# Attention of a graph network: bfloat16 message parts, float32 query products, shared wait registers, listed blocks

## The edit

The queries stay in float32 (before: three bfloat16 parts per block, written by POOL). The product of one-hot and queries is five float32 products instead of fifteen bfloat16 ones. A message is split into three bfloat16 parts, by two copies on ACT and two subtractions on DVE, and summed by five bfloat16 products 192 wide, one group later; DVE then adds the three parts and adds the sum to the nodes. The zeroing product per group goes. Waits that have one register value in common share it, blocks and rows are read from lists that DVE makes once, and destination ids are loaded for three and two groups at a time.

```diff
-                    for s in range(SPLIT):
-                        mm = nc.tensor.matmul(to[:, k * D:(k + 1) * D], turned[:, k, :], block_rows[:, s * D:(s + 1) * D],
-                                              start=False, stop=False)
+                    mm = nc.tensor.matmul(to[:, k * D:(k + 1) * D], turned[:, k, :], block_rows, start=False, stop=False)
...
-                pe.wait_ge(p.hot_c, g + 1)
-                nc.tensor.matmul(ps_query[u][:, 0:K * D], ones16[:], zeros16[:], start=True, stop=False)
+                pe.wait_ge(p.hot_c, g + (PREPARED + 1))
...
-                        of = (u - 1) % SLOTS
-                        pe.wait_ge(p.message, g + SLOTS)
-                        sum_messages(ps_node[(u + QUERIES) % SLOTS], hot32[:, of], message[:, of])
+                        of = (u - 2) % SLOTS
+                        pe.wait_ge(p.parted, g + QUERIED)
+                        queries_follow = not (last and u + QUERIES >= SLOTS)
+                        sum_messages(ps_node[(u + QUERIES) % SLOTS], hot[:, of], message_parts[:, of], last=not queries_follow)
...
+            def split_message(p, u, g):
+
+                act.wait_ge(p.message, g + SLOTS)
+                hold(act)
+                nc.scalar.copy(message_parts[:, u, :, 0:D], message[:, u]).then_inc(p.high, 1)
+                act.wait_ge(p.rest, g + QUERIED + 1)
+                hold(act)
+                nc.scalar.copy(message_parts[:, u, :, D:2 * D], message[:, u]).then_inc(p.middle, 1)
...
                     nc.scalar.activation(weight, clipped[:], ACT.Exp).then_inc(p.weight, 1)
+                    split_message(p, (u - 1) % SLOTS, g)
...
-                nc.scalar.activation(apart, ids, ACT.Square, bias=opposite[:, bass.ds(b, 1)]).then_inc(done, 1)
+                nc.scalar.activation(into, ids.rearrange("n (e k) -> n k e", k=K), ACT.Square, bias=opposite[:, bass.ds(b, 1)]).then_inc(done, 1)
                 act.wait_ge(done, count)
-                nc.scalar.activation(into, apart.rearrange("n (e k) -> n k e", k=K), ACT.Relu, bias=unit[:], scale=-1.0).then_inc(ready, 1)
+                nc.scalar.activation(into, into, ACT.Relu, bias=unit[:], scale=-1.0).then_inc(ready, 1)
...
+            def join_sums(into, sums):
+                return v.tensor_reduce(into, sums.rearrange("p (s f) -> p f s", s=SPLIT), AX, ALU.add)
...
+            def rest_of_message(u, g):
+
+                dve.wait_ge(p.high, g + QUERIED + 1)
+                v.tensor_tensor(message[:, u], message[:, u], message_parts[:, u, :, 0:D], ALU.subtract).then_inc(p.rest, 1)
+
+            def low_part(u, g):
+
+                dve.wait_ge(p.middle, g + QUERIED + 1)
+                v.tensor_tensor(message_parts[:, u, :, 2 * D:], message[:, u], message_parts[:, u, :, D:2 * D], ALU.subtract).then_inc(p.parted, 1)
...
-                    score_edges(s, u, g)
-                    if not (last and u + 1 == SLOTS):
-                        one_hot(g + 1, block_at(words[u + QUERIES + 2][1]), hot32[:, (u + 1) % SLOTS])
-
-                    dve.wait_ge(x.added, words[u + QUERIES][0] + 1)
-                    add_sums(words[u][1], ps_node[u])
+                    score_edges(u, g)
+                    one_hot(g, block_at(blocks[u]), hot[:, u])
                     weigh(u, g)
-                    extra_sums(words[u + QUERIES], g - 1)
+                    rest_of_message((u - 1) % SLOTS, g)
+                    join_sums(joined, ps_node[u]).then_inc(p.joined, 1)
+                    low_part((u - 1) % SLOTS, g)
+
+                    dve.wait_ge(p.joined, g + QUERIED + 1)
+                    add_sums(rows_of[u], joined)
+                    extra_sums(words[u], g - 1)
...
+    pauses = [i * RING * K // PAUSES for i in range(PAUSES)]
...
-                            if phase == 2 and at % 2 == 0:
-                                pool.wait_ge(p.query, T * RING + (at + QUERIED))
...
                             for k in range(K):
+                                if phase == 2 and at * K + k in pauses:
+                                    pool.wait_ge(p.query, T * RING + (at + QUERIED))
+                                    hold(pool)
                                 row_gather(into[:, at % SLOTS, k, 0:width], src_ids[:, at, k:k + 1], p.got[at % SLOTS])
...
-                if c > 0:
-                    split_queries(c - 1)
-            split_queries(CHUNKS - 1)
```

More of the change, by code:

```diff
@@ L47 @@
 QUERIES = 3
-QUERIED = 1
+LEAD = QUERIES + 2
+QUERIED = 5
+PAUSES = 10
+PREPARED = 1
 W = 10
@@ L184, in program @@
         after_h = node_h[:].rearrange("p b f -> p (b f)")
-        hot32 = after_h[:, 0:SLOTS * K * P].rearrange("p (u k n) -> p u k n", u=SLOTS, k=K)
-        at = SLOTS * K * P
-        hot32_x = after_h[:, at:at + K * P].rearrange("p (k n) -> p k n", k=K)
+        part = K * ROW // 2
+        message_parts = after_h[:, 0:SLOTS * part].bitcast(BF16).rearrange("p (u k f) -> p u k f", u=SLOTS, k=K)
+        at = SLOTS * part
+        hot_x = after_h[:, at:at + K * P // 2].bitcast(BF16).rearrange("p (k n) -> p k n", k=K)
+        at += K * P // 2
+        joined, joined_x = after_h[:, at:at + D], after_h[:, at + D:at + 2 * D]
+        at += 2 * D
+        hotT_x = after_h[:, at:at + K * P].rearrange("p (k n) -> p k n", k=K)
         at += K * P
[L189 to L193, removed]
+        q_block_x = after_h[:, at:at + D]
+        at += D
         edge_ids = after_h[:, at:at + SLOTS * K * P].bitcast(I32).rearrange("p (u e) -> p u e", u=SLOTS)
         at += SLOTS * K * P
[L197 to L202, removed]
+        hotT = after_h[:, at:at + SLOTS * K * P].rearrange("p (u k e) -> p u k e", u=SLOTS, k=K)
+        at += SLOTS * K * P
+        q_block = after_h[:, at:at + SLOTS * D].rearrange("p (u f) -> p u f", u=SLOTS)
+        at += SLOTS * D
+        LISTED = G + LEAD + 8
+        block_list = after_h[0:1, at:at + LISTED].bitcast(I32)
+        row_list = after_h[0:1, at + LISTED:at + 2 * LISTED].bitcast(I32)
+        assert at + 2 * LISTED <= NB * 2 * D
         squares = after_h[:, NB * D:].rearrange("p (b f) -> p b f", b=NB)
@@ L325, in program @@
         x_in = sem("x_in")
+        lists_ready = sem("lists_ready")
         w_landed = sem("w_landed")
@@ L370, in __init__ @@
                     self.ee = [sem(f"att_ee{i}") for i in range(len(PARTS))]
-                    self.ids = [sem(f"att_ids{u}") for u in range(SLOTS)]
+                    self.ids = [sem(f"att_ids{i}") for i in range(len(PARTS))]
+                    self.keyed, self.reduced = sem("att_keyed"), sem("att_reduced")
                     self.apart = sem("att_apart")
@@ L378, in __init__ @@
                     self.message = sem("att_message")
+                    self.high, self.rest, self.middle, self.parted = (sem(f"att_{n}") for n in ("high", "rest", "middle", "parted"))
+                    self.joined = sem("att_joined")
         class Stage:
@@ L400, in __init__ @@
                 self.query = sem("x_query")
-                self.hot32, self.summed, self.added = sem("x_hot32"), sem("x_summed"), sem("x_added")
+                self.hot, self.summed, self.joined, self.added = (sem(f"x_{n}") for n in ("hot", "summed", "joined", "added"))
         sum_x, sum_h, att, extra = Pass("sx"), Pass("sh"), Pass("att"), Extra()
@@ L441, in group_words, with listed, split_word, raw_words @@
             return [(w & 65535, (w >> 16) & 127, w >> 23) for w in words]
+        def listed(engine, words, turn, ahead, n, least, most):
+            _, values = nc.values_load_multi_w_load_instructions(
+                words[0:1, bass.ds(turn * SLOTS + (LEAD - ahead), n)],
+                engines=[engine], min_val=least, max_val=most,
+                skip_runtime_bounds_check_because="the lists hold blocks of nodes and the rows' places, by the table")
+            return values
+        def split_word(w):
+            return w & 65535, (w >> 16) & 127, w >> 23
+        def raw_words(engine, turn, ahead, n):
+            return listed(engine, table, turn, ahead, n, 0, 2**31 - 1)
         tiles_at = {}
@@ L546, in feed_attention, with load_ids, reload_ids @@
                 sp.wait_ge(d_kvq.stored, 16 * CHUNKS)
[L548 to L554, removed]
+                def load_ids(t, part):
+                    first, end = PARTS[part]
+                    sp.dma_start(edge_ids[:, first:end, :].rearrange("p u e -> p (u e)"),
+                                 dst[bass.ds((t * SLOTS + first) * GE, (end - first) * GE)].rearrange("(o e) -> o e", o=1).to_broadcast([P, (end - first) * GE])
+                                 ).then_inc(p.ids[part], 16)
+                def reload_ids(t, part):
+                    sp.wait_ge(p.hot_c, t * SLOTS + (PARTS[part][1] - SLOTS + 1 + PREPARED))
+                    load_ids(t, part)
                 def products(t, part):
@@ L560, in products, with turn @@
                                  ee_v[:, bass.ds(t * SLOTS + first, end - first), :]).then_inc(p.ee[part], 16)
```

(138 more changed lines are left out.)

81 lines of the change are left out of this document (39 added, 42 removed).

## What the kernel has to compute

```python
# x (12500, 64) f32; src, dst (400000,) int32, dst sorted ascending;
# dst = 12500 * uniform ** 2, so destinations are denser at low nodes
edge_index = jnp.stack([src, dst])
x = _layernorm(x + sage_two_layers(x, edge_index, ...))      # two gathers of x[src], summed by dst
# the attention, N nodes, H = 4 heads of D = 16
Qh = (x @ Wq.T + bq).reshape(n, H, D)
Kh = (x @ Wk.T + bk).reshape(n, H, D)
Vh = (x @ Wv.T + bv).reshape(n, H, D)
Ee = (edge_attr @ We.T + be).reshape(-1, H, D)
score = (Kh[src] * Qh[dst] * (1.0 / np.sqrt(D)) * Ee).sum(-1)
score = jnp.exp(jnp.clip(score, -5.0, 5.0))
msg = Vh[src] * score[..., None]
wV = jax.ops.segment_sum(msg, dst, num_segments=n)
x = _layernorm(x + wV.reshape(n, H * D))
```

## Where the time went without the edit

| what | before |
|---|---|
| time, median of 3 runs | 10424.58 us (10422.52 to 10451.33) |
| time of the profiled execution | 10432.34 us |
| its span | 10430.6 us |
| PE busy, whole span | 7134.3 us (68%) |
| DVE busy, whole span | 4951.3 us (47%) |
| ACT busy, whole span | 2825.2 us (27%) |
| POOL busy, whole span | 7749.5 us (74%) |
| from 6600 us to 10430 us: PE, DVE, ACT, POOL busy | 2343.82, 2033.70, 1882.85, 2869.66 us |
| granted TensorE clock in that stretch | 0.52 of full speed |

### Its profile

One profiled execution on the slowest core, in us unless ns is written; L12 is line 12 of the kernel. 1 busy time (PEld: TensorE's weight loads), 2 busy tenths in 40 slices (PEclk: granted clock), 3 DMA queues, 4 the chain that ended last, 5 costly groups with the idle time before them and its releaser, 6 DMA issues.

```text
span 10430.6 us, 193473 instructions
## 1 busy us (share of the span) xinstructions
PE 7134.3 (68%) x51673; PEld 6327.8 (61%) x51674; DVE 4951.3 (47%) x11919; ACT 2825.2 (27%) x4770; POOL 7749.5 (74%) x8221
## 2 busy tenths in 40 slices
PE   5777777777777777677777777555566666666665
PEld 5666666666666556566666666555555555556565
DVE  5444444444444444444444445555555555555555
ACT  1111111111111111111111113444444445555554
POOL 6777777777775777777777776777777777777776
PEclk8777777777786777777777777555555555555555
DMA  4333332332322222222222222444444444444444
GB/s 78 69 67 73 67 69 67 68 68 67 74 66 51 54 53 54 53 55 57 54 53 53 57 53 77 131 132 132 131 132 131 131 133 132 130 132 132 131 132 110
DMA packets 951491, 915.03 MB, mean 88 GB/s; under 512 B 484897, under 2 KB 740545, under 8 KB 950545
## 3 DMA queue, kind: packets, MB, share of 16 engines
q0 software_dynamic: 260000, 369.16, 16.2%
q1 hardware_dynamic: 605345, 430.43, 15.7%
q10 hardware_dynamic: 85325, 105.63, 3.0%
HBM read 789.35 MB, written 115.24 MB: 87 GB/s over the span
## 4 chain that ended last, share of the span: by engine, by line
POOL 47%; issue 23%; PE 16%; DMA 6%; DVE 4%; POOLq 1%; DVEq 1%; ACT 1%; SPq 0%; ACTq 0%
POOL kv L633 47%; PE ps_sum L731 3%; DMA kv<-in_x,src_ids 2%; PE ps_q L731 2%; PE ps_kv L764 2%; DMA kv<-kv_rows,src_ids 2%; DMA kv<-h_rows,src_ids 2%; PE ps_hot L731 2%; PE ps_e L748 1%; PE ps_kv L773 1%; PE ps_hot L936 1%; PE ps_t L740 1%; PE ps_q L782 1%; POOLq L421 1%; DVE ps_t L1550 0%
## 5 line engine op out<-in xcount | busy, mean ns | idle before, releaser
L633 POOL DMA_INDIRECT kv<-kv_rows,src_ids x3125 | 2948.8, 944 | 953.1 <-issue 927.8
L633 POOL DMA_INDIRECT kv<-h_rows,src_ids x2500 | 2361.4, 945 | 847.4 <-issue 822.1
L633 POOL DMA_INDIRECT kv<-in_x,src_ids x2500 | 2360.4, 944 | 788.6 <-issue 746.6
L731 PE MATMUL ps_sum<-kv,hot 128*128 128x65 f32 x5000 | 895.9, 344 | 769.1 <-DMA kv<-h_rows,src_ids 311.8
L731 PEld LDWEIGHTS ps_sum<-kv,hot 128*128 128x128 f32 x5000 | 852.3, 260 | 836.9 <-issue 836.1
L731 PE MATMUL ps_q<-kv,message 128*128 128x65 f32 x5000 | 765.7, 309 | 415.4 <-DMA kv<-h_rows,src_ids 221.9
L1099 ACT ACTIVATE node_h<-node_h,unit 128x640 bf16<-128x640 f32 x722 | 1040.9, 1442 | 23.6
L731 PEld LDWEIGHTS ps_q<-kv,message 128*128 128x128 f32 x5000 | 730.4, 227 | 489.2 <-issue 486.0
L936 PE MATMUL ps_kv<-message,node_h 128*128 128x64 f32 x2510 | 588.0, 419 | 473.2 <-DVE message L1559 417.3
L1326 DVE TENSOR_SCALAR between<-ps_t,message 128x980 bf16<-128x980 f16 x1250 | 895.5, 716 | 0.0
L936 PEld LDWEIGHTS ps_kv<-message,node_h 128*128 128x128 f32 x2510 | 543.2, 323 | 497.1 <-DVE message L1559 436.6
(11 more groups left out here) (255 smaller groups left out, 12021.5 us busy)
## 6 DMA issues: line engine op xcount, KB each, us to landing
node_h<-in_dst SPq DMA_DIRECT2D x625, 320.0 KB
node_q<-in_edge_attr SPq DMA_DIRECT2D x125, 480.0 KB
edge_space<-ee_rows SPq DMA_DIRECT2D x125, 480.0 KB
kv<-kv_rows,src_ids POOLq DMA_INDIRECT x3125
kv<-in_x,src_ids POOLq DMA_INDIRECT x2500
node_q<-in_edge_attr SPq DMA_DIRECT2D x125, 320.0 KB
kv<-h_rows,src_ids POOLq DMA_INDIRECT x2500
edge_space<-ee_rows SPq DMA_DIRECT2D x125, 320.0 KB
```

What stands on the lines that cost most here:

```text
L633: nc.gpsimd.indirect_dma_start(out=into_slot, out_offset=None, in_=table_rows, in_offset=bass.IndirectOffsetOnAxis(ap=ids, axis=0),).then_ ...
L731: mm = nc.tensor.matmul(to[:, 0:D + 1], one_hots[:, k, :], sum_rows[:, u, k, :], start=(k == 0), stop=(k == K - 1))
```

## On the chip

The edit cost 0.93% of the run time.

The kernel after the change takes 10526.09 us (median of 8 runs, 10519.0 to 10537.59) against 10423.9 us (median of 8 runs) of the kernel before on the same chip. The ratio is 1.0093, 95% interval 1.0082 to 1.0104: slower by 0.9%. The interval lies outside the 0.3% that was called no change.

What follows compares the result with a forecast made beforehand. The prediction took POOL's back-to-back gathers to bound the attention, with other engines' work off the path. To 10425 us it added 15 us for DVE's late lag and the drain, making 10440 us, range 10415 to 10500 us.

Steps and rivals of the forecast that it cites:

- That POOL sets the pace of the attention, with 1.25 us a gather, and that no gather is taken away: Attention: POOL issues gathers back to back, 3902 us for 3125 gathers, 6.24 us a group; the change removes none.
- That PE, ACT and DVE work lies off the path, so that a gather stays at 0.944 us: Attention: DVE waits for gathered rows, 1051.0 us in 3000 us, so other engines' work costs no time; a gather takes 0.944 us.
- That a group on DVE comes to 5.0 us: Attention, DVE: some 3.3 us of work a group, 1.3 us more and about 0.4 us of waiting, under POOL's 6.24 us.
- That a group which crosses into a further block costs 5.4 us more on DVE and ACT: Near the attention's end: each crossing costs about 3 us on DVE and 2.4 us on ACT; 3.3 groups a block.
- That DVE falls behind by 10 to 15 us at the end: Last hundred groups: 21.9 us of DVE against 20.6 us of gathers a block, so DVE may lag some 10 to 15 us.
- That the drain adds 3 us: End of the attention: the drain with its five serial joins adds 3 us.
- That the removal of POOL's splitting gains nothing: Ahead of the attention: POOL's splitting of queries ends about when the keys are stored, so no gain was counted.
- The strongest way to the slower side: Attention: splitting's ping-pong between ACT and DVE makes groups 5.5 us, deficit from block 40, some 85 us; slower by over 0.3%: 0.34.

## Afterwards

### Why the prediction was wrong

The prediction was 10440 us in a range of 10415 to 10500 us, within 0.3% of before as the likeliest case. Measured were 10526.09 us against 10423.9 us.

**The main cause.** The change slows the kernel by 0.9% in two ways of about the same size. Its two DVE subtractions read both operands from SBUF and hold up gathers that start just behind them: 176 gathers over 1.0 us, 42.3 us. And DVE's turn of five groups grows past the 31.2 us that POOL needs for the turn's 25 gathers, once blocks hold few edges: 41.6 us of waits of POOL behind 9750 us and some 7.5 us of a later end. With the subtractions' second operand in PSUM (zeros, so nothing is subtracted) and two of DVE's three register loads a turn (and one of ScalarE's two) left out, the kernel took 1.0008 times the time before (0.9995 to 1.0020) instead of 1.0093 times, and the attention lost 9.9 us instead of 100.6 us.

**That POOL sets the pace of the attention, with 1.25 us a gather, and that no gather is taken away: right.** In the kernel after, too, nearly all gaps between gathers are 0.30 us, up to 9750 us. Behind that DVE sets the pace.

**That PE, ACT and DVE work lies off the path, so that a gather stays at 0.944 us: this step failed.** A gather's length was taken as given, whatever DVE does at the same moment. In the trace before it couldn't be seen to vary: DVE's tensor-tensor instructions in the attention each had an operand in PSUM, and no gather was over 1.0 us. With both operands in SBUF they hold a gather that starts just behind them. When the columns that the one-hot instruction reads were moved from PSUM to SBUF in the kernel before, and nothing else, 534 gathers got longer, by 175.5 us in sum, and the kernel took 1.0192 times as long. When the second operand of the subtractions was moved to PSUM in the kernel after, the 42 us went away and the subtractions took as long as ever. The Trainium skill, "SBUF — State Buffer", section "Who interferes with whom", has the rule: a VectorE instruction with two SBUF inputs contends with a GpSimd instruction that reads SBUF, as its second input comes through the read interface that both share. The runs here agree: 42.3 us and 175.5 us of held gathers with two operands in SBUF, and 0.1 us with one in PSUM. The gathers' ids lie in SBUF; that reading them is what is held up is not shown. The diff told it: both operands of each new subtraction, `message` and `message_parts`, lie in SBUF.

**That a group on DVE comes to 5.0 us: mis-sized in its parts.** It measures 4.53 us inside a turn. But a change of turn costs DVE some 3.9 us, 0.8 us a group, which the sum left out: its three register loads, 3.1 us in the mean, stand in no row of busy time. All in all it is 5.3 us.

**That a group which crosses into a further block costs 5.4 us more on DVE and ACT: about right.** Behind 9500 us DVE ran 41 of them in some 29 turns, 1.4 a turn. A turn took 33.2 us there; without 5 x 4.53 + 3.9 us, 6.6 us are left, 4.7 us each.

**That DVE falls behind by 10 to 15 us at the end: mis-sized, and by its own numbers.** The prediction had 21.9 us of DVE against 20.6 us of gathers for a block of 3.3 groups. Over the last hundred groups, 30 blocks, that is 39 us, and it gave no reason for taking 10 to 15 us. The five slots of gathered rows between POOL and DVE only put off POOL's waits; at the end DVE has to work off what has piled up, and the lag shows in full. Measured: 41.6 us of waits and 7.5 us of a later end, 49 us.

**That the drain adds 3 us: mis-sized.** With the subtractions' operand in PSUM and the register loads left out, the time behind the last gather was still 61.2 us against 52.5 us, 8.7 us more.

**That the removal of POOL's splitting gains nothing: a small miss.** In the trace before, POOL's last splitting instruction ended at 6477.14 us and its first attention gather started at 6478.21 us; after, at 6472.97 us, so 5.2 us were won. In two variants of the kernel after the first gather started at 6476.39 and 6472.40 us, so the gain is 2 to 6 us.

The strongest way to the slower side had been put at 10510 us, by a group of 5.5 us on DVE. The effective 5.3 us were near it, with 0.8 us a group from the change of turn, which it did not count, and 0.31 us from the hand-over between ACT and DVE, which it blamed. It left out the held gathers altogether.

### What to carry to other kernels

Where POOL issues gathers without a pause, look at where the operands of every new DVE instruction lie, and keep one of two in PSUM: a subtraction off the path cost 0.24 us for each gather that it held. Count the sequencer too, and turn by turn in the part where the data is worst: DVE was busy for 69% of the last 700 us of the gathers and fell behind there, as register loads and hand-overs aren't in its busy time. Buffers don't hide such a lag if the stage ends before it is worked off.

### What the runs showed of the hardware

How long a gather is held goes by when it starts relative to the DVE instruction with two SBUF operands, and by that instruction's columns. Means over all gathers of the attention behind the first, in bins of 0.05 us around the value given:

| gather starts behind DVE by | one-hot 128x640, columns in SBUF | first subtraction 128x320, after |
|---|---|---|
| 0.00 us | 0.94 us | 0.94 us |
| 0.10 us | 1.10 us (4 of 17 over 1.0) | 1.21 us |
| 0.20 us | 1.50 us | 1.10 us |
| 0.30 us | 1.40 us | 1.00 us |
| 0.40 us | 1.30 us | 0.94 us |
| 0.65 us | 1.04 us | 0.94 us |
| 0.80 us | 0.95 us | 0.94 us |

Where a gather is held, start and length add up to a constant, 1.70 us for the one-hot and 1.30 us for the subtraction, within about 0.01 us. Less the 0.94 us of a free gather, the instruction keeps POOL out until 0.76 us (640 columns) and 0.36 us (320 columns) behind its start, roughly in proportion to its columns. The addition of the joined sums (64 columns, 0.22 us), new with both operands in SBUF too, held a gather by 0.05 us at most. So a gather isn't slowed, it waits, and the whole wait is booked as its busy time: there is no idle row to find it in. Of 99 that began within 0.025 us of the start none was held. Between 0.025 and 0.125 us it goes either way: 4 of 29 were held behind the one-hot, 88 of 104 behind the two subtractions. Where such a gather isn't held the DVE instruction is a little longer.

The timeline of the kernel after shows both subtractions of one group and a gather that meets the second:

```profile
8011.62 0.95 POOL L656 DMA_INDIRECT kv<-kv_rows,src_ids  x1 [0.30 <-issue]
8011.63 0.52 DVE L1611 TENSOR_TENSOR message<-message,node_h 128x320 f32<-128x320 f32 x1
8012.72 0.49 DVE L1616 TENSOR_TENSOR node_h<-message,node_h 128x320 bf16<-128x320 f32 x1 [0.31 <-ACT node_h L1136]
8012.87 1.16 POOL L656 DMA_INDIRECT kv<-kv_rows,src_ids  x1 [0.30 <-issue]
```

The gather at 8011.62 us had begun 0.01 us ahead of the first subtraction: it took 0.95 us, and the subtraction 0.52 us where its like take 0.48. The gather at 8012.87 us began 0.15 us behind the second and took 1.16 us.

A register load of a list took 1.18 us for five words and 2.28 us for ten on DVE in three turns of four, about 0.23 us a word, so two lists of five cost as much as one of ten. In the fourth turn it took 0.59 us and 1.07 us, about half. By the kernels' source the short loads are those whose first word lies at a multiple of four words in its tensor: for DVE's three lists that is a different turn each time, and so it was in the trace. No run moves a list to test it. The Trainium skill, "Runtime: NRT & Kernel Launch", section "Instruction fetch mechanics", gives about 0.2 us a register for a TENSOR_LOAD, of registers that the runtime loads from HBM. The lists here lie in SBUF; the rows of three turns are close to that figure, and those of the fourth are half of it.
